# Attention values with V stationary in 64x32 tiles, denominators spread by a 0/1 matmul, one scaling per strip, new engine order

### What does this kernel compute?

```python
# x: (16, 96, 56, 56).  Part A: a shifted-window transformer block, 64 windows of 7x7 tokens, 12 heads of 8 channels
qkv = (win @ qkv_w.T + qkv_b).reshape(-1, N, 3, nh, hd).transpose(2, 0, 3, 1, 4)      # win: layer-normed windows
attn = jnp.einsum('whnd,whmd->whnm', q * scale, k) + bias + mask
attn = jax.nn.softmax(attn, axis=-1)
out = jnp.einsum('whnm,whmd->whnd', attn, v).transpose(0, 2, 1, 3).reshape(-1, N, C)
out = out @ proj_w.T + proj_b
xres = shortcut + out
h = jax.nn.gelu(_ln(xres, norm2_w, norm2_b) @ fc1_w.T + fc1_b, approximate=False)
xout = xres + (h @ fc2_w.T + fc2_b)
# Part B, on xout: group norm over each image, qkv by 1x1 products, A = sum(cos(K) * V), Y = w_out (A * cos(Q)) + b_out + X
```

### Which lines change?

V is padded to 32 columns for each pair of heads (vpad) and is now the stationary side; the probabilities move, 49 columns at a time. Each product lands in a tile of 64 rows by 32 columns. The three head pairs of a group of 32 output rows write their own eight rows each, and one row each for the denominator, in channel layout, so the transposes back are gone. The two key halves lie in two banks: ScalarE copies one, VectorE adds the other. Once per strip a product with a 0/1 matrix (spread) copies each denominator to the rows of its channels, VectorE takes the reciprocal of all 128x392 of them, and GpSimd multiplies. The projection then has 128 rows, with zeros where nothing lies and the bias in a denominator's row. The order of the work on each engine is new, the pipeline is one half longer (the MLP's end is of strip g-5), and the setup loads the projection's weights in pieces.

```diff
         wv = sb("wv", [128, 2, HG, HD])
         wp = sb("wp", [128, C])
+        spread = sb("spread", [128, 4, 4, HD])
         fc1r = sb("fc1r", [128, HID])
...
         kex = sb("kex", [128, 2, H3, TOK], stage_a)
-        vtok = sb("vtok", [PR, 2, NW, HG, VD], stage_a)
+        vpad = sb("vpad", [PR, 2, NW, HG, 32], stage_a)
         s_b = sb("s_b", [PR, 2, 2, NH, ODD], stage_a)
         mx = sb("mx", [PR, 2, 2 * NH], stage_a)
         pts = sb("pts", [PR, 2, 2, HP * 2, Q], stage_a)
         x2 = sb("x2", [C, 2, WS, HW], stage_a)
-        rec = sb("rec", [PR, 2, 2, 2 * HG], stage_a)
-        ao_t = sb("ao_t", [PR, 2, C], stage_a)
-        ao = sb("ao", [128, NW, Q], stage_a)
+        ao_raw = sb("ao_raw", [128, NW * Q], stage_a)
+        den = sb("den", [128, NW * Q], stage_a)
+        ao = sb("ao", [128, NW * Q], stage_a)
         hid = sb("hid", [128, NF, TOK], stage_a)
         stage_a.close()
...
-        N_LOAD = 20
-        STAGES, HEAD = 4, 8
+        N_LOAD = 18 + 2 * HG + 1
+        STAGES, HEAD = 5, 8
+
+        DEN = 3 * HD
+
+        def slot(p, t):
+
+            return 32 * (p // 3 + 2 * ((p % 3 + t) % 2)) + HD * (p % 3)
 
         def halves(eng, half):
...
@@ -367,21 +379,30 @@
                 nc.gpsimd.tensor_tensor(rows, rows, mx[:, a].unsqueeze(2).to_broadcast([PR, 2 * NH, Q]),
                                         ALU.subtract).then_inc(shifted[a], 1)
 
+            def normed_outputs():
+
+                nc.gpsimd.tensor_tensor(ao[:], ao_raw[:], den[:], ALU.mult).then_inc(ao_ready, 1)
+
             def half(g, e):
                 if live(g - 4, STRIPS):
+                    inv_root(ve2, rs2, mv2, ln2_var, ln2_eps, ln2_rstd, g - 4)
+                if live(g - 4, STRIPS):
                     normalised(xt2, rs2, ln2_centred, ln2_rstd, ln2_applied, g - 4)
-                if live(g - 2, STRIPS):
-                    pool.wait_ge(rowmax[1], g - 1)
-                    shift(1)
                 if live(g, STRIPS):
                     inv_root(ve1, rs1, mv1, ln1_var, ln1_eps, ln1_rstd, g)
                 if live(g, STRIPS):
                     normalised(xt1, rs1, ln1_centred, ln1_rstd, ln1_applied, g)
+                if live(g - 2, STRIPS):
+                    pool.wait_ge(rowmax[1], g - 1)
+                    shift(1)
+                if live(g - 3, STRIPS):
+                    pool.wait_ge(den_inv, g - 2)
+                    if due(g - 3):
+                        pool.wait_ge(proj, g - 3)
+                    normed_outputs()
                 if live(g - 1, STRIPS):
                     pool.wait_ge(rowmax[0], g)
                     shift(0)
-                if live(g - 3, STRIPS):
-                    inv_root(ve2, rs2, mv2, ln2_var, ln2_eps, ln2_rstd, g - 3)
 
             halves(pool, half)
...
+            nc.vector.memset(vpad[:], 0.0).then_inc(set_dve, 1)
+            dve.wait_ge(set_dve, 1)
+            for i in range(3):
+                nc.vector.memset(vpad[:].rearrange("p e w (a i) c -> p (e w a) i c", i=3)[:, :, i, DEN + i:DEN + i + 1], 1.0)
             nc.vector.memset(wk[:], 0.0).then_inc(set_dve, 1)
...
+            dens = ident[:].rearrange("p (c r) -> p c r", c=4)
+            nc.vector.tensor_copy(spread[:, :, 0:3], dens[:, :, DEN:DEN + 3].unsqueeze(3).to_broadcast([128, 4, 3, HD]))
+            nc.vector.tensor_copy(spread[:, :, 3], dens[:, :, DEN:DEN + 1].to_broadcast([128, 4, HD]))
...
-            def normed_outputs(a, t):
-
-                cols = ps[0:PR, BV:BX + 1:BX - BV, 0:2 * HG * VD].rearrange("p t (i d) -> p t i d", d=VD)
-                for rows in (slice(0, Q), slice(ODD, PR)):
-                    ins = nc.vector.reciprocal(rec[rows, a], cols[rows, :, :, HD])
-                ins.then_inc(recip[a], 1)
-                dve.wait_ge(recip[a], t + 1)
-                nc.vector.tensor_tensor(
-                    ao_t[:].rearrange("p u (i t d) -> p t (u i) d", t=2, d=HD), cols[:, :, :, 0:HD],
-                    rec[:, a].unsqueeze(3).to_broadcast([PR, 2, 2 * HG, HD]), ALU.mult).then_inc(ao_normed[a], 1)
+            def joined_outputs(a):
+
+                cols = slice(a * PAIRS * Q, (a + 1) * PAIRS * Q)
+                nc.vector.tensor_tensor(ao_raw[:, cols], ao_raw[:, cols], ps[:, BX, 0:PAIRS * Q], ALU.add
+                                        ).then_inc(ao_joined[a], 1)
+
+            def inverse_denominators(bank):
+
+                nc.vector.reciprocal(den[:], ps[:, bank, 0:TOK]).then_inc(den_inv, 1)
 
             def channel_stats(t, b, chunks):
...
@@ -548,38 +573,45 @@
             def half(g, e):
                 if isinstance(g, int) and g == 1:
                     bias_tables()
+                if live(g - 4, STRIPS):
+                    dve.wait_ge(ln2_tok, g - 3)
+                    ln_stats(5, st2, mv2, xt2, ln2_stats, ln2_var, ln2_eps, ln2_centred, g - 4)
                 if live(g, STRIPS):
                     dve.wait_ge(ln1_tok, g + 1)
-                    ln_stats(5, st1, mv1, xt1, ln1_stats, ln1_var, ln1_eps, ln1_centred, g)
+                    ln_stats(4, st1, mv1, xt1, ln1_stats, ln1_var, ln1_eps, ln1_centred, g)
+                if live(g - 2, STRIPS):
+                    dve.wait_ge(scores[1], g - 1)
+                    biased_scores(1, g - 2, e)
+                if live(g - 2, STRIPS):
+                    if due(g - 2):
+                        dve.wait_ge(shifted[1], g - 2)
+                    row_maximum(1, g - 2)
+                if live(g - 3, STRIPS):
+                    dve.wait_ge(pv[1], g - 2)
+                    dve.wait_ge(ao_half[1], g - 2)
+                    joined_outputs(1)
+                if live(g - 5, STRIPS):
+                    dve.wait_ge(fc2_done, g - 4)
+                    mlp_residual(4, g - 5, 1 - e)
+                if live(g - 3, STRIPS):
+                    dve.wait_ge(den_spread, g - 2)
+                    if due(g - 3):
+                        dve.wait_ge(ao_ready, g - 3)
+                    inverse_denominators(6)
+                if live(g - 1, STRIPS):
+                    dve.wait_ge(scores[0], g)
+                    biased_scores(0, g - 1, 1 - e)
+                if live(g - 2, STRIPS):
+                    dve.wait_ge(pv[0], g - 1)
+                    dve.wait_ge(ao_half[0], g - 1)
+                    joined_outputs(0)
                 if live(g - 3, STRIPS):
                     dve.wait_ge(proj, g - 2)
                     residual(7, g - 3, 1 - e)
                 if live(g - 1, STRIPS):
-                    dve.wait_ge(scores[0], g)
-                    biased_scores(0, g - 1, 1 - e)
-                if live(g - 2, STRIPS):
-                    dve.wait_ge(pv[0], g - 1)
-                    normed_outputs(0, g - 2)
-                if live(g - 3, STRIPS):
-                    dve.wait_ge(ln2_tok, g - 2)
-                    ln_stats(7, st2, mv2, xt2, ln2_stats, ln2_var, ln2_eps, ln2_centred, g - 3)
-                if live(g - 1, STRIPS):
                     if due(g - 1):
                         dve.wait_ge(shifted[0], g - 1)
                     row_maximum(0, g - 1)
-                if live(g - 1, STRIPS):
-                    dve.wait_ge(scores[1], g)
-                    biased_scores(1, g - 1, 1 - e)
-                if live(g - 2, STRIPS):
-                    dve.wait_ge(pv[1], g - 1)
-                    normed_outputs(1, g - 2)
-                if live(g - 1, STRIPS):
-                    if due(g - 1):
-                        dve.wait_ge(shifted[1], g - 1)
-                    row_maximum(1, g - 1)
-                if live(g - 4, STRIPS):
-                    dve.wait_ge(fc2_done, g - 3)
-                    mlp_residual(4, g - 4, e)
                 if isinstance(g, int) and g == STRIPS + STAGES - 1:
                     channel_stats(0, 0, range(NW))
...
-            def outputs(a):
-
-                nc.scalar.copy(ao[0:C, a * PAIRS:(a + 1) * PAIRS],
-                               ps[0:C, BT_, AO_COL:AO_COL + PAIRS * ODD].rearrange("c (w q) -> c w q", q=ODD)[:, :, 0:Q]
-                               ).then_inc(ao_ready[a], 1)
+            def half_outputs(a):
+
+                nc.scalar.copy(ao_raw[:, a * PAIRS * Q:(a + 1) * PAIRS * Q], ps[:, BV, 0:PAIRS * Q]
+                               ).then_inc(ao_half[a], 1)
 
             def gelu(j, bank):
 
@@ -714,8 +745,9 @@
                 nc.scalar.copy(xh2[0:C], ps[0:C, bank, 0:TOK]).then_inc(xh2_ready, 1)
 
             def token_values(bank, e):
-                nc.scalar.copy(vtok[:, e].rearrange("p w i d -> p (w i) d")[:, :, 0:HD],
-                               ps[0:PR, bank, 0:NW * GC].rearrange("p (i d) -> p i d", d=HD)).then_inc(v_ready, 1)
+                nc.scalar.copy(
+                    vpad[:, e].rearrange("p w (a i) (s d) -> p (w a) (i s) d", i=3, d=HD)[:, :, 0:11:5],
+                    ps[0:PR, bank, 0:NW * GC].rearrange("p (m i d) -> p m i d", i=3, d=HD)).then_inc(v_ready, 1)
 
             def spread_keys(bank, e):
...
-                    win_ = a * PAIRS + 2 * u
```

(285 more changed lines are left out.)

98 lines of the change are left out of this document (12 added, 86 removed).

### Where does the old version spend its time?

How to read it: one execution, slowest core, us unless ns; L and a number is a source line. 1 busy time by engine, 2 the same in 40 slices (tenths; PEclk the granted TensorE clock), 3 DMA queues, 4 the chain that set the end, 5 groups by cost and what they waited for, 6 DMA issues and landing times.

```text
span 2622.7 us, 117776 instructions
## 1 busy us (share of the span) xinstructions
PE 2525.0 (96%) x48516; PEld 1844.1 (70%) x48516; DVE 1906.5 (73%) x4751; ACT 1871.4 (71%) x3196; POOL 1483.2 (57%) x1448
## 2 busy tenths in 40 slices
PE   2999999999999999999999999999998899999997
PEld 1777777777777777777777777777775567777776
DVE  4777777777777777777777777777775567777774
ACT  1788888888888888888888888888885445555551
POOL 3555555555555555555555555555553567777773
PEclk9999999999999999999999999999999689999997
DMA  2122222222222222222222222222222122222221
GB/s 32 22 30 30 32 28 28 31 31 28 30 32 28 28 31 30 28 31 31 28 29 31 30 28 32 30 28 30 31 29 41 37 68 74 73 73 73 71 56 47
DMA packets 556717, 98.34 MB, mean 37 GB/s; under 512 B 542235, under 2 KB 555069, under 8 KB 555118
## 3 DMA queue, kind: packets, MB, share of 16 engines
q1 hardware_dynamic: 556142, 97.42, 22.9%
q0 software_dynamic: 512, 0.04, 0.0%
HBM read 58.72 MB, written 38.54 MB: 37 GB/s over the span
## 4 chain that ended last, share of the span: by engine, by line
issue 39%; POOL 32%; PE 24%; DVE 2%; SPq 1%; ACT 0%; POOLq 0%; DMA 0%; DVEq 0%
POOL s_b L367 14%; PE ps L1087 10%; POOL rs L355 9%; POOL xt L361 6%; PE ps L1055 3%; PE ps L1045 3%; PE ps L1064 2%; POOL ve L353 2%; SPq L273 1%; PE ps L872 1%; PE ps L845 1%; PE ps L850 1%; PE ps L888 1%; PE ps L833 1%; PE ps L864 0%
## 5 line engine op out<-in xcount | busy, mean ns | idle before, releaser
L367 POOL TENSOR_TENSOR s_b<-s_b,mx 113x1176 f32<-113x1176 f32 x256 | 559.9, 2187 | 803.0 <-DVE mx L498 803.0
L491 DVE TENSOR_TENSOR s_b<-ps,bmt 113x1176 f32<-113x1176 f32 x256 | 354.4, 1384 | 136.9 <-PE ps L864 136.8
L692 ACT COPY pts<-ps 113x588 f32<-113x588 f32 x512 | 318.4, 648 | 78.2 <-PE ps L872 66.0
L872 PEld LDWEIGHTS ps<-ident,s_b 113*113 113x113 f32 x3072 | 337.7, 180 | 37.9 <-issue 10.9
L872 PE MATMUL ps<-ident,s_b 113*113 113x113 f32 x3072 | 352.0, 265 | 0.3 <-DVE s_b L491 0.3
L498 DVE TENSOR_REDUCE mx<-s_b 113x24 f32<-113x1176 f32 x256 | 350.1, 1368 | 0.1
L888 PEld LDWEIGHTS ps<-vtok,pts 49*49 49x49 f32 x24576 | 305.4, 122 | 56.9 <-issue 56.7
L688 ACT ACTIVATE s_b<-s_b 113x1176 f32<-113x1176 f32 x256 | 310.1, 1211 | 48.9 <-POOL s_b L367 48.9
L888 PE MATMUL ps<-vtok,pts 49*49 49x9 f32 x24576 | 329.1, 189 | 1.0 <-issue 1.0
L845 PE MATMUL ps<-xh,fc 97*128 97x392 f32 x768 | 323.3, 503 | 1.2 <-ACT xh L714 1.2
L792 ACT ACTIVATE sq<-ps 98x384 f32<-98x384 f32 x256 | 125.5, 490 | 267.9 <-PE ps L1087 256.4
(11 more groups left out here) (104 smaller groups left out, 4577.5 us busy)
## 6 DMA issues: line engine op xcount, KB each, us to landing
xi<-y_scratch SPq DMA_DIRECT2D x16, 1176.0 KB, 7.2
out<-ob SPq DMA_DIRECT2D x128, 147.0 KB, 1.9
xl<-x SPq DMA_DIRECT2D x64, 139.1 KB, 3.4
xr<-x SPq DMA_DIRECT2D x64, 139.1 KB, 2.4
y_scratch<-xo SPq DMA_DIRECT2D x64, 139.1 KB
xl<-x SPq DMA_DIRECT2D x64, 79.5 KB, 2.0
xr<-x SPq DMA_DIRECT2D x64, 79.5 KB, 2.7
y_scratch<-xo SPq DMA_DIRECT2D x64, 79.5 KB, 1.9
```

What stands on the lines that cost most here:

```text
L367: nc.gpsimd.tensor_tensor(rows, rows, mx[:, a].unsqueeze(2).to_broadcast([PR, 2 * NH, Q]), ALU.subtract).then_inc(shifted[a], 1)
L491: nc.vector.tensor_tensor(s_b[:, a].rearrange("p u (i j) k -> p (u i) j k", j=NJ)[:, :, :, 0:Q], ps[0:PR, 0:NJ, 0:2 * SP_].rearrange("p j ...
L692: nc.scalar.copy(pts[:, u], ps[0:PR, 2 * u:2 * u + 2, 0:HP * PT_].rearrange("k b (c q) -> k b c q", q=ODD)[:, :, :, 0:Q]).then_inc(probs_t ...
L872: ins = nc.tensor.transpose(ps[0:PR, 2 * u + p // HP, p % HP * PT_:p % HP * PT_ + PR], s_b[:, a, u].rearrange("p h k -> p (h k)")[:, 2 * p ...
```

### How fast was the old version?

| what | value |
|---|---|
| time, median of 3 runs | 2629.41 us (2615.89 to 2668.39) |
| the profiled execution's own time | 2624.78 us |
| its span in the profile | 2622.7 us |
| TensorE busy in the span | 96% |
| VectorE, ScalarE, GpSimd busy | 73%, 71%, 57% |
| granted TensorE clock, mean | 0.98 |
| 500 to 700 us of the span: TensorE, VectorE busy, granted clock | 200.00 us, 150.27 us, 1.00 |

### What did the forecast say?

Part A was taken as bound by TensorE; a strip went 15.2 - 0.5 (work) + 1.3 (waiting) = 16.0 us, +100 us, plus about 10 for pipeline and weights. Forecast 2735 us, range 2565 to 2830.

### What happened to the run time?

The edit cost 4.3% of the run time.

The kernel after takes 2739.3 us (2732.54 to 2746.53, 4 runs) against 2630.31 us for the kernel before: ratio 1.0434, 95% interval 1.0374 to 1.0494. Slower, and 4 us from the time forecast.

The account below looks back on a forecast made before the run.

Parts of the forecast that it names:

- the time forecast: The whole kernel after the change: 2735 us, with slower by over 2% given a chance of 0.56.
- Reciprocals cost per element: VectorE's wide reciprocal: 6 to 8 ns an element, so 392 take 2.5 to 3.3 us, once a strip.
- The place of the wait and its size: TensorE's next values product waits behind the reciprocal on bank 6, about 0.7 to 1.5 us a strip.
- the 1.3 that the sum took: TensorE's waiting as added to a strip's time: 15.2 - 0.5 + 1.3 = 16.0 us.
- the way to the other side: VectorE's reciprocal: 300 ns are fixed cost, the long one takes 0.6 us, TensorE never waits, 2570 us; faster by over 2%: 0.26.
- The saving of the product with V: TensorE's product with V: a quad falls from 1.22 to about 0.8 us, saving 0.8 us a strip.
- a floor: Product with V: a tile's 51 ns on a nine-column record is a minimum, under which 49 moving columns fit.
- the heads' order keeps only about six tiles busy: Product with V: of eight tiles about six stay busy, bringing a quad to about 0.8 us.
- -0.5 us of TensorE's work: Net per strip: product with V saves 0.8 us, transposes give back 0.4, spreading product costs 0.7; -65 us in all.
- The 10 us for the longer pipeline and the pieces of the weights: Pipeline and setup: together they add about 10 us to the kernel's time.

### Why was the prediction right, and which of its steps missed?

**The main cause of the measured outcome is the wait for the wide reciprocal.** Inverting the spread denominators, 392 in each of 128 rows, takes VectorE 2.61 us a strip, and TensorE's next product with V must wait for it because both use bank 6. TensorE idles 0.87 us a strip there, 111 us over 128 strips, about what the kernel lost (109 us). With a copy (0.57 us) in the reciprocal's place and all else of the change kept, the kernel took 2619.27 us against 2613.06 for the kernel before on the same chip. Its undisturbed strips take 15.12 us, against 15.27 before and 16.10 after, so the reciprocal's length costs 0.98 us a strip: 0.93 before the product with V and the rest around the projection, which waits for GpSimd's multiplication behind the reciprocal.

**Reciprocals cost per element: right.** The prediction read this from a small operation that was too slow for its size (24 elements, 300 ns) and set 6 to 8 ns an element, 2.5 to 3.3 us. Measured 2607 ns; (2607 - 300) / (392 - 24) = 6.3 ns an element, where an addition or subtraction from PSUM costs (558 - 354) / (384 - 196) = 1.1. An element here is one of a row: 128 rows of 392 took the 2607 ns together. The Trainium skill, "VectorE: DVE Perf Modes", in the walkthrough of the 8-slice pipeline under "First, the fixed hardware budget", says that reciprocal is an iterated divide with a repeat count of 8. The trace shows it nearly six times as slow per element as an addition; no run here shows the count.

**The place of the wait and its size: right.** Foreseen was a wait of 0.7 to 1.5 us, from 2.0 us of TensorE's work between the spreading product and the one that needs bank 6 again. The wait was 0.87, inside that but below the 1.3 that the sum took; the reciprocal was at the short end. That the projection would wait for GpSimd right after was also foreseen. It does, for about 0.07 us: the product with V ahead of it takes 1.14 us to the projection's start, and 1.07 where a copy releases GpSimd early. With one MLP product of about 0.7 us moved into that gap the kernel took 2689.18 us, and about 0.25 us of the wait was left. That a reciprocal of about 0.6 us would leave TensorE no wait was named as the way to the other side; the run with the copy has no wait, but only draws level (ratio 1.0028) and does not come to the 2570 us that were named. Its undisturbed strips gain 0.15 us and not 0.5, for the next reason, and about four strips in ten lose this again, some of them more: a pause inside the product with V, of up to 0.6 us, that the kernels before and after do not show and whose cause stays open.

**The saving of the product with V: wrong in size, and in its mechanism.** The prediction said that the 51 ns that one tile spent on a record of nine columns was a floor, under which 49 columns would fit, so that eight tiles would bring a quad from 1.22 to 0.8 us. It went to 1.07 with no wait behind it, 0.3 us a strip instead of 0.8. With the columns doubled to 98 a quad took 1.54 us. So records in eight tiles start 11.0 ns apart with 49 columns and 16.0 with 98, and the scores' records, with 147 columns, 21. Each 49 columns more cost 5.0 ns; by the same line the first 49 do too, and 6 ns are left that do not depend on the columns. A floor that hid the 49 would have made the first step the smaller one. Before, four tiles and nine columns gave 12.7 ns. If the tiles share the work evenly, 5.0 by eight is 40 ns of a tile for 49 columns, which fits the 41 by which one record grew; the fixed part is then 47 ns of a tile with eight tiles and 51 - 7.5 = 43 before. So twice the tiles were nearly eaten by five times the columns.

That reading by tiles is argued, not shown. The products fall unevenly: by the program, the four busiest tiles take 16 of a quad's 96 records each, one in 66 ns on average, which is less than the 88 that the reading gives a record. And the product for the values, 32 records in two tiles (97x49, 48 columns), takes 0.87 us, 54 ns of a tile, of which only 14 would be fixed. The prediction's estimate that the heads' order keeps only about six tiles busy has no support: six by 5.0 ns are 30, not 41. Visiting the eight tiles in a cycle, which leaves their shares as they are, took 0.02 us off a quad. What sets the fixed part stays open.

The Trainium skill, "TensorEngine Tiling (Array Packing)", under "Instruction Overhead", says that a matmul has about 60 cycles of overhead and that a free dimension (the columns moved) of 1 has the latency of one of 60. In the time between these tiled records nothing of that kind shows, and the measurement decides: with columns free up to 60, the step from 49 to 98 would be smaller than that from 98 to 147, and both are 5 ns.

**Two errors cancelled.** The forecast summed -0.5 us of TensorE's work and +1.3 of waiting; measured were -0.15 and +0.98. Both net to +0.8. The 10 us for the longer pipeline and the pieces of the weights were about 3 (TensorE's first product starts 3.5 us later). The time forecast to 4 us is luck to that extent; what was right is the sign and the wait.

### What carries over to other kernels?

Price a reciprocal per element from a small one in the trace before widening it: here it was 6.3 ns an element of a row, and with the denominators in channel layout VectorE inverts 392 in a row where it had inverted 24 four times. When another engine's operation grows on a bank that the bottleneck engine needs next, compare its length with the work that lies between; 2.6 us and the hand-overs against 2.0 us of cover made the loss. Inverting before spreading would still leave 392 in a row, so by the same price (an estimate) it would be no shorter; whether another bank or another place in the order for it helps was not tried.

When the sides of many small tiled matmuls are swapped, count both parts of the time between records, the fixed one and that of the moved columns, from records of the same kind in the trace; more tiles alone do not say what is gained.

### What did the runs show that was not expected?

- In eight tiles (49x32 and 32x49) the time between float32 records is a sum, about 6 ns and 5.0 ns for each 49 columns. Other tilings of this kernel have other fixed parts.
- The order in which eight tiles are visited made next to no difference (1.06 us a quad, or 1.04 in a cycle), even where a tile came again after four products with four others unused in between.
- Without the wait the product with V paused in about four strips of ten, which took back most of what the change had gained; nothing tried tells why.
- Filling a wait with work from behind it gave back 0.45 us of 0.66: the moved work had been cover for the next hand-over, where 0.20 us of waiting appeared.
